# Attention scores computed with keys on the partitions, two alternating tiles for the transposed adjacency, and the setup product split in two steps

**Profiler page.** The page is one execution under the profiler, slowest core; times in us unless marked ns, Lnnn a source line. Parts: engine busy times, 40 slices in busy tenths (PEclk is TensorE's granted clock), DMA queues, the critical chain, the costliest instruction groups (busy, mean ns, idle before and its releaser), DMA issues.

```text
span 1059.4 us, 21720 instructions
## 1 busy us (share of the span) xinstructions
PE 1026.7 (97%) x8376; PEld 913.4 (86%) x8376; DVE 839.8 (79%) x2247; ACT 654.5 (62%) x1755; POOL 485.2 (46%) x298
## 2 busy tenths in 40 slices
PE   8899999999999999999999999999999999998876
PEld 7688898898989889898988889898988989897764
DVE  4666878878797888879788887978888797978566
ACT  3444855839475683948568394856839485673724
POOL 2315363745435364543536464353546445351613
PEclk9999999999999999999999999999999999999998
DMA  6110101011110101111010111101011110000001
GB/s 228 50 61 9 62 2 61 21 41 51 33 59 21 51 21 41 51 41 50 22 50 22 40 51 41 51 21 50 31 32 51 41 51 21 32 2 11 21 1 40
DMA packets 17383, 43.35 MB, mean 41 GB/s; under 512 B 2048, under 2 KB 2048, under 8 KB 17152
## 3 DMA queue, kind: packets, MB, share of 16 engines
q1 hardware_dynamic: 17280, 41.97, 11.8%
HBM read 33.57 MB, written 8.39 MB: 40 GB/s over the span
## 4 chain that ended last, share of the span: by engine, by line
PE 92%; ACT 3%; DVE 3%; issue 1%; POOL 0%; DMA 0%; POOLq 0%; SPq 0%; DVEq 0%
PE ps L476 83%; PE ps L788 5%; PE ps L729 1%; ACT pr L948 1%; PE ps L579 1%; PE ps L715 1%; DVE pr L1245 1%; PE ps L659 1%; DMA pr<-in_weights 0%; DVE mx L1250 0%; DVE st L1067 0%; DVE aT_rest L1147 0%; ACT aT_high L885 0%; POOL rstd L1331 0%; ACT up_high L925 0%
## 5 line engine op out<-in xcount | busy, mean ns | idle before, releaser
L948 ACT ACTIVATE pr<-pr,mx 128x128 f32<-128x128 f32 x384 | 149.4, 407 | 9.6 <-DVE mx L1250 9.6
L1377 POOL TENSOR_TENSOR pr<-pr,den 128x1024 f32<-128x1024 f32 x64 | 122.1, 1916 | 56.6 <-DVE den L1265 56.6
L1331 POOL TENSOR_TENSOR rstd<-var,neg_half 128x4 f32<-128x4 f32 (+1 forms) x84 | 73.5, 876 | 143.9 <-DVE var L1078 143.9
L1083 DVE TENSOR_SCALAR x<-x,mv,rstd 128x256 f32<-128x256 f32 x256 | 90.6, 417 | 38.8 <-POOL rstd L1331 38.0
L1356 POOL TENSOR_TENSOR x<-x,rows 128x1024 f32<-128x1024 f32 x16 | 38.1, 2381 | 178.6 <-PE ps L476 178.6
L1067 DVE BATCH_NORM_STATS2 st<-x 128x6 f32<-128x256 f32 x256 | 91.6, 415 | 0.7
L1361 POOL TENSOR_TENSOR up_rest<-upT,up_high 128x1024 fp32r<-128x1024 f32 x32 | 81.9, 2561 | 0.0
L1245 DVE TENSOR_TENSOR pr<-ps,adjB 128x1024 f32<-128x1024 f32 x64 | 75.2, 1218 | 7.3 <-PE ps L476 7.3
L948 ACT ACTIVATION_READ_ACCUMULATOR pr<-pr,mx 128x1 f32 x384 | 79.1, 206 | 0.0
L902 ACT COPY s_s<-ps 128x512 f32<-128x512 f32 x32 | 18.8, 587 | 95.2 <-PE ps L476 95.2
L1250 DVE TENSOR_REDUCE mx<-pr 128x8 f32<-128x1024 f32 x64 | 76.4, 1201 | 0.0
(11 more groups left out here) (199 smaller groups left out, 3310.7 us busy)
## 6 DMA issues: line engine op xcount, KB each, us to landing
xT<-in_xT SPq DMA_DIRECT2D x16, 512.0 KB, 3.7
x<-in_x SPq DMA_DIRECT2D x16, 512.0 KB, 3.3
out_x<-x SPq DMA_DIRECT2D x32, 256.0 KB, 2.1
adjA<-in_adj SPq DMA_DIRECT2D x16, 256.0 KB, 2.7
adjTA<-in_adjT SPq DMA_DIRECT2D x16, 256.0 KB, 2.7
adjB<-in_adj SPq DMA_DIRECT2D x16, 256.0 KB, 2.9
pr<-in_weights SPq DMA_DIRECT2D x2, 512.0 KB, 6.0
qkT<-in_weights SPq DMA_DIRECT2D x1, 1024.0 KB, 12.1
```

The source lines that it names most:

```text
L948: act.activation(pr[:, b, k, :], pr[:, b, k, :], ACT.Exp, bias=mx[:, b, k:k + 1], accum_out=den[:, b, 0, k:k + 1]).then_inc(exp_ready, 1)
L1083: dve.tensor_scalar(t[:, b, :], t[:, b, :], mv[i][:, b, 0:1], rstd[i][:, b:b + 1], ALU.subtract, ALU.mult).then_inc(ready, 1)
L1331: pool.tensor_tensor(rstd[i][:, bs], var[i][:, bs], neg_half[:, bs], ALU.pow).then_inc(rstd_ready[i], len(pairs))
L1377: pool.tensor_tensor(pr[:, b], pr[:, b], den[:, b, 1, :].unsqueeze(2).broadcast_to([P, HEADS, P]), ALU.mult).then_inc(pr_ready, 1)
```

**Starting point.**

| | before |
|---|---|
| time, median of 3 runs (lowest to highest) | 1061.04 us (1059.98 to 1061.5) |
| profiled execution, its time / its span | 1061.14 us / 1059.4 us |
| PE busy | 1026.7 us (97%) |
| PEld busy | 913.4 us (86%) |
| DVE busy | 839.8 us (79%) |
| ACT busy | 654.5 us (62%) |
| POOL busy | 485.2 us (46%) |
| chain that ended last | PE 92%, ACT 3%, DVE 3%, issue 1% |

**Reference program.**

```python
# layer 0: attention weighted by the adjacency
query = x @ Wq.T + bq; keyt = x @ Wk.T + bk; value = x @ Wv.T + bv
weight = adj * exp(einsum('bqd,bkd->bqk', query, keyt))
weight = weight / weight.sum(axis=2, keepdims=True)
x = layernorm(x + einsum('bqk,bkd->bqd', weight, value))
# layer 1: three graph convolutions, adj @ (x @ W) + b, relu after the first two
x = layernorm(x + gcn(x, adj))
# layer 2: two hypergraph convolutions with H = (adj != 0), relu and layer norm between
x = layernorm(x + hyper(x, adj) + x)
# layer 3: attention of 8 heads, scores * scale * 2 * adj, softmax, output product
x = layernorm(x + mha(x, adj))
```

**Modification.** The two factors of the setup product change places, so that the scores come out with keys on the partitions. The product of exponential and adjacency, now with the transposed adjacency, is then p0T as it stands: att_turn on PE and the copy on ACT are gone, as is adjA with its load, and DVE writes p0T directly. The transposed adjacency has two tiles, used by even and odd groups, and a tile is reloaded for the group after the next. The setup product is signalled by halves, and its bias vectors are a step of their own (set_vec). att_out of the third graph takes PSUM bank 1 and that of the fourth bank 0, the reverse of before. The lists of all engines are put in a new order: in the prologue set_down comes after att_t and att_v0 instead of before them, and keep_busy occurs 4 times instead of 7, in the epilogue 8 times instead of 10. In the rounds DVE's att_exp comes after the second mha_scores instead of before it.

```diff
@@ PROLOGUE, PE (cut) @@
-    "PE": [("keep_busy2", 0), ("set_att", 0), ("keep_busy0", 0), ("keep_busy4", 0), ("set_down", 0), ("att_t", 0),
-        ("att_t_rest", 0), ("att_v0", 0), ("att_v1", 0), ("att_scores", 0), ("set_wo", 0), ("att_turn", 0),
+    "PE": [("keep_busy2", 0), ("keep_busy5", 0), ("set_att", 0), ("set_vec", 0), ("att_t", 0), ("att_t_rest", 0),
+        ("att_v0", 0), ("set_down", 0), ("att_v1", 0), ("att_scores", 0), ("set_wo", 0), ("att_out", 0), ("gram", 0),
...
@@ SCHEDULE (cut: PE, DVE, SP) @@
-    "PE": [("B", "gcn_3a0"), ("A", "att_t"), ("A", "att_t_rest"), ("C", "mha_xt"), ("B", "gcn_3a1"),
+    "PE": [("A", "att_t"), ("B", "gcn_3a0"), ("A", "att_t_rest"), ("C", "mha_xt"), ("B", "gcn_3a1"),
...
-        ("C", "mha_v1"), ("A", "att_turn"), ("B", "hyper_x"), ("A", "att_out"), ("B", "hyper_up01"), ("A", "gram"),
+        ("C", "mha_v1"), ("B", "hyper_x"), ("A", "att_out"), ("B", "hyper_up01"), ("A", "gram"),
...
-        ("B", "x1_means0"), ("B", "x1_stats"), ("B", "x1_norm"), ("A", "incidence"), ("C", "mha_scores0"),
-        ("C", "mha_max0"), ("A", "att_exp"), ("C", "mha_scores1"), ("C", "mha_max1"), ("C", "mha_div0"),
-        ("C", "mha_max2"), ("A", "att_out"), ("B", "hyper_rest0"), ("A", "att_res1"), ("C", "mha_div1"),
+        ("B", "x1_means0"), ("B", "x1_stats"), ("A", "incidence"), ("B", "x1_norm"), ("C", "mha_scores0"),
+        ("C", "mha_max0"), ("C", "mha_max1"), ("C", "mha_scores1"), ("A", "att_exp"), ("C", "mha_max2"),
+        ("C", "mha_div0"), ("A", "att_out"), ("A", "att_res1"), ("B", "hyper_rest0"), ("B", "hyper_rest1"),
...
-    "SP": [("B", "gcn_3a1"), ("A", "att_turn"), ("A", "att_scores"), ("A", "att_out"), ("C", "x3_norm0"),
-        ("C", "mha_scores1"), ("C", "x3_norm1")],
+    "SP": [("A", "att_out"), ("A", "att_scores"), ("C", "mha_scores1"), ("B", "gcn_3a1"), ("C", "x3_norm0"),
+        ("C", "x3_norm1")],
...
-        adjA = sb("adjA", [P, GB, P]); adjTA = sb("adjTA", [P, GB, P])
+        adjT = [sb(f"adjT{i}", [P, GB, P]) for i in range(2)]
...
-        e0 = p0 = sb("e0_p0", [P, GB, P])
-        p0T = sb("p0T", [P, N4]); rs0 = sb("rs0", [P, GB]); x0 = sb("x0", [P, GB, D])
+        e0 = sb("e0", [P, GB, P]); p0T = sb("p0T", [P, GB, P]); rs0 = sb("rs0", [P, GB]); x0 = sb("x0", [P, GB, D])
...
         def att_bank(b):
-            return (b + 2) % 4
+            return (2, 3, 1, 0)[b]
...
-            def next_adjTA(g):
-                if not final(g):
+            def later_adjT(g):
+                if g + 2 < NG:
                     sp.wait_ge(gcn_done, 2 * g + 2)
                     sp.wait_ge(inc_ready, g + 1)
-                    sp.dma_start(adjTA[:], A["adjT"][g + 1]).then_inc(adjTA_in, 16)
+                    sp.dma_start(adjT[g % 2][:], A["adjT"][g + 2]).then_inc(adjT_in[g % 2], 16)
@@ PE @@
-                        mm(ps[:, m, 0:D], wq0[:, o, m * P:(m + 1) * P], wk0[:, o, :], o, C)
+                        last = mm(ps[:, m, 0:D], wk0[:, o, m * P:(m + 1) * P], wq0[:, o, :], o, C)
+                    last.then_inc(att_mm, 1)
+
+            def set_vec(g):
+                pe.wait_ge(rep_ready, 1)
+                for m in range(C):
                     for o in range(C):
-                        mm(ps[:, m, D:D + 1], wk0[:, o, m * P:(m + 1) * P], bq0[:, o, :], o, C)
+                        mm(ps[:, 4, m:m + 1], wq0[:, o, m * P:(m + 1) * P], bk0[:, o, :], o, C)
                     for o in range(C):
-                        mm(ps[:, m, D + 1:D + 2], wq0[:, o, m * P:(m + 1) * P], bk0[:, o, :], o, C)
-                pe.wait_ge(rep_ready, 1)
+                        mm(ps[:, 4, C + m:C + m + 1], wk0[:, o, m * P:(m + 1) * P], bq0[:, o, :], o, C)
                 for o in range(C):
-                    last = mm(ps[:, 4, 0:1], rep(o), bk0[:, o, :], o, C)
-                last.then_inc(att_mm, 1)
+                    last = mm(ps[:, 4, 2 * C:2 * C + 1], rep(o), bk0[:, o, :], o, C)
+                last.then_inc(vec_mm, 1)
...
-            def att_turn(g):
-                if first(g):
-                    pe.wait_ge(ident_ready, 2)
+            def att_out(g):
                 for b in range(GB):
-                    pe.wait_ge(p0_ready, GB * g + b + 1)
-                    last = pe.transpose(ps4[:, 1, b], p0[:, b, :], ident[:])
-                last.then_inc(p0T_done, 1)
-
-            def att_out(g):
-                pe.wait_ge(p0T_ready, g + 1)
-                for b in range(GB):
+                    pe.wait_ge(p0T_ready, GB * g + b + 1)
                     if b < 2 and not (isinstance(g, int) and g < 2):
                         pe.wait_ge(v3_ready, 2 * g - 3 + b)
-                    mm(ps[:, att_bank(b), 0:D + 1], p0T[:, b * P:(b + 1) * P], v0[:, b, 0:D + 1]).then_inc(att_done, 1)
+                    mm(ps[:, att_bank(b), 0:D + 1], p0T[:, b, :], v0[:, b, 0:D + 1]).then_inc(att_done, 1)
@@ ACT @@
+                if not first(g):
+                    act.wait_ge(p0T_ready, GB * g)
                 for b in range(GB):
                     act.activation(e0[:, b, :], ps4[:, 0, b], ACT.Exp, bias=off0[:, b:b + 1]).then_inc(e0_ready, 1)
-
-            def att_turn(g):
-                act.wait_ge(p0T_done, g + 1)
-                act.copy(p0T[:], ps[:, 1, :]).then_inc(p0T_ready, 1)
@@ DVE @@
-                        dve.wait_ge(adjA_in, 16 * g + 16)
-                    dve.tensor_tensor(p0[:, b, :], e0[:, b, :], adjA[:, b, :], ALU.mult).then_inc(p0_ready, 1)
+                        dve.wait_ge(adjT_in[g % 2], 16 * (g // 2) + 16)
+                    dve.tensor_tensor(p0T[:, b, :], e0[:, b, :], adjT[g % 2][:, b, :], ALU.mult).then_inc(p0T_ready, 1)
...
```

More of the change, by code:

```diff
@@ L62 @@
 PROLOGUE = {
-    "PE": [("keep_busy2", 0), ("set_att", 0), ("keep_busy0", 0), ("keep_busy4", 0), ("set_down", 0), ("att_t", 0),
-        ("att_t_rest", 0), ("att_v0", 0), ("att_v1", 0), ("att_scores", 0), ("set_wo", 0), ("att_turn", 0),
[4 rows of a table removed]
-        ("att_v0", 1), ("att_v1", 1), ("att_scores", 1), ("hyper_x", 0), ("att_turn", 1), ("att_out", 1),
[4 rows of a table removed]
-        ("gram_turn", 1), ("gcn_3s1", 1), ("att_t", 2), ("att_t_rest", 2), ("gcn_3a0", 1), ("mha_xt", 0),
[9 rows of a table removed]
-    "DVE": [("set_rep", 0), ("set_att", 0), ("set_reps", 0), ("rest_WoT", 0), ("rest_att", 0), ("rest_Wv0T", 0),
-        ("set_down", 0), ("rest_W2", 0), ("incidence", 0), ("rest_WupT", 0), ("rest_Wv3T", 0), ("rest_W1", 0),
-        ("rest_WdownT", 0), ("att_exp", 0), ("set_wo", 0), ("rest_Wqk3T", 0), ("att_out", 0), ("att_res1", 0),
[20 rows of a table removed]
@@ L107 @@
[L107 to L111, removed]
[10 rows of a table removed]
@@ L122 @@
-    "POOL": [("att_t", 0), ("x_rest0", 0), ("x0_stats0p", 0), ("x0_stats1p", 0), ("x_rest", 0), ("att_t", 1),
[5 rows of a table removed]
-    "SP": [("att_scores", 0), ("att_out", 0), ("att_turn", 0), ("gcn_3a1", 0), ("att_scores", 1), ("att_out", 1),
-        ("att_turn", 1), ("gcn_3a1", 1), ("att_scores", 2), ("att_out", 2), ("att_turn", 2), ("mha_scores1", 0),
-        ("x3_norm0", 0), ("x3_norm1", 0)],
+    "PE": [("keep_busy2", 0), ("keep_busy5", 0), ("set_att", 0), ("set_vec", 0), ("att_t", 0), ("att_t_rest", 0),
+        ("att_v0", 0), ("set_down", 0), ("att_v1", 0), ("att_scores", 0), ("set_wo", 0), ("att_out", 0), ("gram", 0),
[3 rows of a table added]
+        ("att_t_rest", 1), ("att_v0", 1), ("att_v1", 1), ("att_scores", 1), ("hyper_x", 0), ("att_out", 1),
[13 rows of a table added]
@@ new lines @@
+    "DVE": [("set_rep", 0), ("set_att", 0), ("rest_att", 0), ("set_vec", 0), ("rest_Wv0T", 0), ("set_reps", 0),
+        ("incidence", 0), ("rest_W2", 0), ("rest_WupT", 0), ("set_down", 0), ("rest_Wv3T", 0), ("att_exp", 0),
[21 rows of a table added]
+    "ACT": [("x_high", 0), ("high_att", 0), ("high_Wv0T", 0), ("att_v0", 0), ("high_WupT", 0), ("high_W3", 0),
[19 rows of a table added]
+    "SP": [("att_scores", 0), ("att_out", 0), ("gcn_3a1", 0), ("att_scores", 1), ("att_out", 1), ("gcn_3a1", 1),
+        ("att_scores", 2), ("att_out", 2), ("mha_scores1", 0), ("x3_norm1", 0), ("x3_norm0", 0)],
@@ L340, in build @@
         wdown_in = sem("wdown_in"); wqk_in = sem("wqk_in")
-        ones_ready = sem("ones_ready"); fill_ready = sem("fill_ready"); att_mm = sem("att_mm"); down_mm = sem("down_mm"); wo_mm = sem("wo_mm")
-        rep_ready = sem("rep_ready"); reps_ready = sem("reps_ready"); att_ready = sem("att_ready"); down_ready = sem("down_ready")
+        ones_ready = sem("ones_ready"); fill_ready = sem("fill_ready"); att_mm = sem("att_mm"); vec_mm = sem("vec_mm"); down_mm = sem("down_mm"); wo_mm = sem("wo_mm")
+        rep_ready = sem("rep_ready"); reps_ready = sem("reps_ready"); att_ready = sem("att_ready"); vec_ready = sem("vec_ready"); down_ready = sem("down_ready")
         high_ready = {name: sem(f"{name}_high_ready") for name in PARTED}
@@ L349, in build @@
         gx_rest = sem("gx_rest"); x2T_rest = sem("x2T_rest")
```

(57 more changed lines are left out.)

**Forecast.** The prediction took PE as the limit in the twelve rounds and the prologue as serial. Its terms, 6.6 (turns) + 1 (copy waits) + 5 (first group) + 0.5 (epilogue) = 13 us saved, gave 1048 us, range 1042 to 1055 us.

**Outcome.** Run time went down by 1.3%.

The change made the kernel faster: 1045.92 us (median of 4 runs, 1045.38 to 1048.25) against 1060.51 us (1059.52 to 1061.5) measured beside it, a ratio of 0.9871 with a 95% interval of 0.9858 to 0.9883, that is 12.4 to 15.1 us. The forecast was 1048 us.

The account below looks back on a forecast made before the run.

Parts of the forecast that it names:

- about 5 us from the prologue: Prologue: the first group ends about 5 us earlier, from constant products gone (3.6 us) and att_out starting sooner (1.5 us).
- the missing turn and copy: All groups: 6.6 us for turns after the first group, about 1 us of copy waits, 1.5 us in the first group.
- the rest of the prologue: Prologue: eight constant products between set_att and set_down go, 3.6 us; set_down costs PE the same in its later place.
- PE is the limit of the rounds, so its turns are time: Twelve rounds: PE has no slack, so four turns fewer save 0.44 us per group, 7.0 us over sixteen groups.
- The first group gains 1.5 us from the missing turn and copy: First group: att_out follows the products directly, an estimated 1.5 us sooner than its start at 31.69 us.
- about 1 us of waits for the copy goes: Behind the first group: PE's waits for the copy of p0T vanish, about 1 us in all.
- The prologue gains 3.6 us by the constant products that are gone: Prologue, between set_att and set_down: eight constant products leave PE's serial path, saving 3.6 us.
- What is won in the prologue reaches the end: Prologue to end: with the first group about 5 us earlier, later work follows, since PE is the limit.
- The epilogue gives at most 0.5 us: Epilogue: fewer constant products save no more than 0.5 us, as they fill gaps there.
- The strongest way to the other side: Rounds: PE waits 1.2 us for p0T in each, 14 us come back, time ends at 1062 us; slower given 0.03.

**Why the prediction was right.**

The kernel became faster because PE, which is busy for 59.96 of 60 us in the rounds, has less to do in each round and is through the prologue sooner. The forecast was 13 us less, with 0.44 us for each of the sixteen groups and about 5 us from the prologue; 14.6 us less were measured. The two causes are the right ones, and each was shown by a run. With the turns (and the copy behind them) alone taken out the kernel went from 1059.67 to 1054.10 us, 5.6 us. With the new prologue, the split setup product and the two adjacency tiles as well, and the rounds and the end in their old order, it went from 1059.27 to 1047.43 us, 11.8 us, so these are worth another 6.3 us (6.9 us by the ratios, 0.9949 and 0.9884). The step from there to the whole change (ratio 0.9871, interval 0.9858 to 0.9883, against 0.9884, interval 0.9869 to 0.9899) is within the scatter. The two adjacency tiles have no run of their own, but PE waits for nothing between 190 and 850 us in the kernel before either, so there is no wait in that stretch that they could have taken away.

That the sum came so near is partly luck. What it gave for the missing turn and copy, 6.6 + 1 + 1.5 = 9.1 us, measured 5.6 us; the 3.6 us that it gave for the rest of the prologue measured 6.3 to 6.9 us. The two errors are of like size and opposite sign.

**PE is the limit of the rounds, so its turns are time: right, and of the right size.** Four turns were priced at 0.44 us from the start-to-start distance of a like set of turns. With the turns alone taken out a round fell from 61.43 to 60.98 us, by 0.45 us. With the whole change it is 60.90 us; the further 0.08 us, some 1 us over the twelve rounds, come with the new order of the rounds' lists, since the whole change with the old epilogue has 60.90 us and with the old rounds too 60.99 us.

**The first group gains 1.5 us from the missing turn and copy, and about 1 us of waits for the copy goes: this term of the sum was too large.** With the turns alone taken out, att_out of the first group did start 1.74 us sooner, at 29.95 instead of 31.69 us. But DVE had a weight split of 1.22 us in its list ahead of the step that takes up att_out's result and came to it only 0.39 us sooner, at 32.04 instead of 32.43 us. PE's wait for DVE grew from 1.25 to 2.60 us, and PE's next step started 0.40 us sooner, not 1.5 us. It was read off as a saving because only PE's row was looked at, and not when the engine that takes up the result was free. Behind that wait the granted clock was 0.50 from 36 to 38 us, where it was 1.00 before, and the eight constant products there took 1.36 us longer. The waits for the copy, 1.0 us in the second and third group, did go, with 0.5 us of waits for DVE in their place. By the step that opens the last layer (mha_xt) the first group had gained 0.14 us and the second 0.20 us. Whether the wait brought the fall of the clock is open: with the new prologue and the old epilogue, or the old rounds too, PE waited 2.45 us at the same place, and the clock stayed at 1.00 from 28 to 36 us. The whole change still has such a wait, 2.63 us, with a weight split of 1.22 us in DVE's list amid the results of att_out; what moving that split is worth was not tried.

**The prologue gains 3.6 us by the constant products that are gone, and set_down, another product of the setup, costs the same in its new place: mis-sized, in pieces that partly cancel.** This is read from PE's timelines; no run undid the pieces one by one. The first scores start 4.25 us sooner. The constant products are 3.56 us of that, as forecast; the setup product with its vectors takes 4.73 instead of 7.70 us, which was not foreseen; set_down takes 3.26 instead of 4.23 us. Against this stand 0.67 us of waiting for the split product, 0.11 us of a later start, and 2.47 us more for att_t (the first group's product with the split weights) and the values (8.74 instead of 6.27 us), most of which run at half the granted clock, from 10.8 to 16.8 us. That last piece differs between executions: with the same prologue and the old epilogue, or the old rounds too, the clock was 0.50 from 10.8 to 14 us only, and the first scores started at 21.57 and 21.51 us, some 5.5 us sooner than before. Until the first group's mha_xt the gain of the whole change grows to 5.3 us, and to the second group's to 6.7 us; the pieces of this growth were not traced. Of the product's speed, two undoings were tried one at a time: with the second set of constant products ahead of it taken out, product and vectors took 5.5 us, and with the vectors put back between its halves 4.2 us. Neither alone brings the 7.7 us back, and both together were not tried without the other changes, so the cause of the faster product is open.

**What is won in the prologue reaches the end: right.** With the new prologue the second group came 7.94 us sooner in the trace than with the turns alone taken out, and the span ended 7.9 us sooner; by the medians it is 6.7 us (1054.10 and 1047.43 us). With PE's old order of the first steps put into the finished kernel, att_out came 8.1 us later and the time rose by 7.6 us.

**The epilogue gives at most 0.5 us: right.** With the old epilogue the finished kernel took 1046.21 instead of 1045.92 us. The trace of the whole change gains some 2.6 us behind the thirteenth group's mha_xt all the same. Two turns fall there, and up to the last group's mha_xt (1002.75 against 1015.88 us) the lead grows from 12.5 to 13.1 us; the other 1.9 us arise in the last group's last layer, 41.6 us long against 43.5 us. That stretch took 42.3 us with the turns alone taken out and its other lists as before, and 42.2 us in the finished kernel with the old epilogue, so by these traces the epilogue's new lists make at most 0.7 us of it; the rest is open, and may be scatter.

**The strongest way to the other side, PE waiting for p0T in each round, did not come up.** Between 190 and 850 us PE's waits of the kernel after have no entry at all, and DVE, with the second masking ahead of att_exp, is 50.2 us busy in 60 us.

**What to carry to other kernels.**

Where one engine is busy without a gap, price what it no longer does by the start-to-start distance of its own rows; here that held to a hundredth of a microsecond per round (0.44 us priced, 0.45 us measured). Where the work is serial, a step taken out is worth only as much as the engine behind it can start sooner, so look up in that engine's list what stands ahead: here 1.74 us on PE left 0.40 us. And a list of one engine from one schedule need not suit the lists of the others: with the old order of the first steps on PE alone, the first att_out came at 33.63 us and the kernel took 1053.49 us, while with the old lists on all engines and only the turns taken out it came at 29.95 us and the kernel took 1054.10 us.

**What was not expected of the hardware.**

The granted clock's row and the matmuls' pace do not always say the same. In the kernel before the row is 1.00 from the first instruction, yet the eight constant products at 13.01 us take 3.56 us up to the next step, 0.445 us each, and the same eight at 50.39 us take 1.94 us, 0.243 us each. PE had waited 1.72 us for the weights up to 5.31 us and worked without a gap from there to the slow ones. The page "TensorE: Matmul & The Clock Gate" of the Trainium skill, in its Part 1 on the clock gate, says that the throttled level is the default and that activity releases it; the trace agrees with the first by these durations (1.8 to 1, near the 2 to 1 of the levels of 2.4 and 1.2 GHz), though not by the row of the clock, and the release came late: the full pace is there at 21.22 us, where one product of 512 columns starts every 0.23 us. So at the start of this kernel the distance between like matmuls tells the level, and the row does not.

After the change the row does show a fall, right behind the 20 one-column matmuls of the vectors and ahead of att_t. The stretch in the kernel after:

```profile
core 0: us, PE busy (x) PEld busy (x) DVE busy (x) ACT busy (x) POOL busy (x), PEclk, DMA share, GB/s
...
9.00:10.10 1.10, 1.10 (x11) 1.07 (x10) 0.92 (x1) 0.15 (x1) 1.10 (x1) 1.00 0.99 309
10.10:10.80 0.70, 0.06 (x1) 0.00 (x0) 0.70 (x3) 0.00 (x0) 0.12 (x2) 0.52 1.00 389
10.80:16.80 6.00, 5.98 (x16) 4.82 (x17) 5.22 (x19) 0.62 (x1) 2.37 (x1) 0.50 1.02 424
```

PE's wait of 0.67 us for the split product does not bring the fall: the clock is down from the wait's start, and with one set of constant products fewer ahead of the setup product, where att_t follows the vectors without a wait, the row is 0.50 from 12.0 to 15.4 us too. With the vectors between the halves of the product the clock stayed at 1.00 from 10 to 15 us in spite of a longer wait, 1.21 us, and att_t ran at the full rate; the time did not fall for it (1046.77 us). Of the 1.26 us that the first scores gained, 0.37 us were left at att_out, where PE waited 0.70 us for DVE.
